# BitNet stage: input tile and inner activations transposed by DMA instead of TensorE and ScalarE

**Trace summary.** How to read it: one execution, slowest core, us unless ns; L and a number is a source line. 1 busy time by engine, 2 the same in 40 slices (tenths; PEclk the granted TensorE clock), 3 DMA queues, 4 the chain that set the end, 5 groups by cost and what they waited for, 6 DMA issues and landing times.

```text
span 1781.0 us, 29956 instructions; the slowest of 8 cores (1769.9 to 1781.0 us)
## 1 busy us (share of the span) xinstructions
PE 1651.2 (93%) x10156; PEld 781.9 (44%) x10156; DVE 1047.7 (59%) x1702; ACT 695.2 (39%) x916; POOL 225.4 (13%) x339
## 2 busy tenths in 40 slices
PE   3799978888888999998999999999999999999997
PEld 1344433344444444443444444444444444444443
DVE  4657755766545667778878756344444444444443
ACT  3446756789989232520402202222222222222221
POOL 2000023422212111121222210000000000000000
PEclk9899989999999999999999999999999999999999
DMA  9748787654576589885775783000000011100000
GB/s 187 171 162 253 227 192 172 171 164 163 166 161 185 169 222 325 254 285 176 216 250 169 237 280 148 1 30 30 30 30 30 30 33 36 36 33 31 24 28 32
DMA packets 82166, 246.73 MB, mean 139 GB/s; under 512 B 10713, under 2 KB 27225, under 8 KB 79074
## 3 DMA queue, kind: packets, MB, share of 16 engines
q1 hardware_dynamic: 61874, 163.01, 29.5%
q0 software_dynamic: 14384, 58.73, 13.3%
q10 hardware_dynamic: 5760, 23.07, 3.8%
HBM read 216.44 MB, written 53.50 MB: 152 GB/s over the span
## 4 chain that ended last, share of the span: by engine, by line
PE 66%; DVE 12%; DMA 9%; issue 6%; ACT 4%; SPq 1%; DVEq 1%; POOL 0%; ACTq 0%; POOLq 0%
PE p_d L755 12%; PE p_g L742 12%; PE p_u L742 12%; PE p_h L649 10%; PE p_mlp L719 6%; ACT b_pt L1223 4%; PE p_ac L556 3%; PE p_st L529 2%; PE p_trd L435 2%; PE p_hj L461 2%; DMA scr_b<-a_bhml 2%; PE p_hj L479 1%; DVE a_tr L845 1%; PE p_mi L599 1%; DMA c_wst<-wgt 1%
## 5 line engine op out<-in xcount | busy, mean ns | idle before, releaser
L1223 ACT ACTIVATE b_pt<-p_st,a_bneg 128x1024 bf16<-128x1024 f32 (+1 forms) x288 | 286.8, 1075 | 51.1 <-PE p_st L529 48.6
L1097 DVE SCALAR_TENSOR_TENSOR d_h<-p_u,g_dcu,d_sg 128x512 f32<-128x512 f32 x128 | 95.9, 749 | 332.2 <-PE p_u L742 317.5
L742 PE MATMUL p_g<-d_wg,d_xqt 128*128 128x512 fp8e4 x1024 | 241.9, 379 | 3.2 <-DVE d_h L1097 1.8
L742 PE MATMUL p_u<-d_wu,d_xqt 128*128 128x512 fp8e4 x1024 | 241.9, 379 | 0.0
L649 PE MATMUL p_h<-c_xn2t,c_w1b 128*128 128x512 bf16 x1024 | 227.8, 384 | 7.2 <-DVE g_wcol L1016 7.1
L755 PE MATMUL p_d<-d_wd,d_hqt 128*128 128x512 fp8e4 x1024 | 231.1, 379 | 0.9 <-ACT d_hqt L1281 0.9
L719 PE MATMUL p_mlp<-c_w2b,c_h1t 128*128 128x512 bf16 x1024 | 225.5, 381 | 0.0
L1309 ACT ACTIVATE d_sg<-p_g,g_dcg 128x512 f32<-128x512 f32 x128 | 88.2, 689 | 310.8 <-PE p_g L742 310.8
L1255 ACT ACTIVATE c_h1t<-p_h,c_cols 128x512 bf16<-128x512 f32 x128 | 88.1, 688 | 273.6 <-PE p_h L649 269.3
L649 PEld LDWEIGHTS p_h<-c_xn2t,c_w1b 128*128 128x128 bf16 x1024 | 100.8, 99 | 129.6 <-issue 14.2
L719 PEld LDWEIGHTS p_mlp<-c_w2b,c_h1t 128*128 128x128 bf16 x1024 | 100.6, 98 | 121.8 <-issue 2.2
(11 more groups left out here) (146 smaller groups left out, 1661.4 us busy)
## 6 DMA issues: line engine op xcount, KB each, us to landing
a_wst<-wgt SPq DMA_DIRECT2D x32, 512.0 KB, 5.1
a_wst<-wut SPq DMA_DIRECT2D x32, 512.0 KB, 5.8
c_wst<-wgt SPq DMA_DIRECT2D x32, 512.0 KB, 6.2
c_wst<-wut SPq DMA_DIRECT2D x32, 512.0 KB, 5.3
c_wst<-wdt SPq DMA_DIRECT2D x32, 512.0 KB, 5.3
scr_w<-c_wq POOLq DMA_DIRECT2D x96, 128.0 KB, 5.0
c_wmc<-wdt ACTq DMA_DIRECT2D x20, 512.0 KB, 6.9
b_xt<-x SPq DMA_DIRECT2D x16, 512.0 KB, 5.1
```

The source lines that it names most:

```text
L742: mm = pe.matmul(p[n % 2][:], s_xqt[t % 2][:, k * 128:(k + 1) * 128], w8[:, k * INNER + oc * 512:k * INNER + (oc + 1) * 512], start=(k == ...
L1097: v.scalar_tensor_tensor(h[:, oc * 512:(oc + 1) * 512], p_u[n % 2][:], s_dcu[:, t:t + 1], s_sg[n % 2][:], ALU.mult, ALU.mult).then_inc(d_h, 1)
L1223: a.activation(s_pt[n % 4][:].rearrange("p (s q) -> p s q", s=2)[:, :, lo:512], p_st[n % 2][:].rearrange("p (s q) -> p s q", s=2)[:, :, lo ...
```

**Timings so far.**

| | us |
|---|---|
| median of 3 runs | 1782.69 (1782.37 to 1783.33) |
| profiled execution, slowest core | span 1781.0 |
| PE busy over the span | 1651.2 (93%) |
| DVE busy | 1047.7 (59%) |
| ACT busy | 695.2 (39%) |
| transposes of `d_hq`, PE, 1110 to 1781 us | 38.9 (x512) |
| copies to `d_hqt`, ACT | 65.5 (x64) |

**Reference program.**

```python
# x: (8, 2048, 1024); per sequence:
x = layernorm(x + attn_block(x))          # attention and a 1024 -> 4096 -> 1024 GELU MLP
# BitNet stage (INNER = 4096)
def bitlinear(x, w):                       # int8-like activations, ternary weights
    s = 127 / clip(max|x| over the row, 1e-5);  xq = clip(round(x * s), -128, 127) / s
    c = 1 / clip(mean|w|, 1e-5);                wq = clip(round(w * c), -1, 1) / c
    return xq @ wq.T
h = silu(bitlinear(x, w_gate)) * bitlinear(x, w_up)   # (2048, 4096)
y = bitlinear(h, w_down)                               # (2048, 1024)
out = layernorm(x + y)
```

**Modification.** The transposes on TensorE, their PSUM use and the copies on ScalarE are gone. The sync queue issues transposing DMAs: one for the input tile, from device memory (`scr_xq`) into `d_xqt`, and four for the quarters of `d_hq` into `d_hqt`, from SBUF to SBUF. The down matmuls wait once, for all four quarters of their tile. VectorE writes a buffer of `d_hq` again when all four turns out of it have landed. The queue's order in round t is: turn of input tile t+1, load of the `x2` tile t, four turns of `d_hq` of tile t-1. SBUF addresses of the other tiles are kept by a pad.

```diff
--- before.py
+++ after.py
@@ -219,7 +219,7 @@
     s_y = [sb(f"d_y{i}", [128, DM], F32, stD) for i in range(2)]
     s_sg = [sb(f"d_sg{i}", [128, 512], F32, stD) for i in range(2)]
     sb("d_pad3", [128, 2048], F32, stD)
-    s_xq = [sb(f"d_xq{i}", [128, DM], BF16, stD) for i in range(2)]
+    sb("d_pad4", [128, 2 * DM], BF16, stD)
     s_xqt = [sb(f"d_xqt{i}", [128, DM], BF16, stD) for i in range(2)]
     p_tr0 = ps("p_trd0", [128, 1024], BF16, stD)
     p_g = [ps("p_g0", [128, 512], F32, stD)]
@@ -267,7 +267,7 @@
     g8_ld = [sem(f"g8_ld{i}") for i in range(2)]; u8_ld = [sem(f"u8_ld{i}") for i in range(2)]
     d8_ld = [sem(f"d8_ld{i}") for i in range(4)]
     dq_ld = [sem(f"dq_ld{i}") for i in range(2)]; dx_ld = [sem(f"dx_ld{i}") for i in range(2)]
-    d_tp = sem("d_tp"); d_tc = sem("d_tc"); d_g = sem("d_g"); d_u = sem("d_u")
+    dh_ld = [sem(f"dh_ld{i}") for i in range(2)]; d_g = sem("d_g"); d_u = sem("d_u")
     d_s = sem("d_s"); d_h = sem("d_h"); d_q = sem("d_q"); d_dn = sem("d_dn")
     e_y = sem("e_y"); e_v = sem("e_v"); e_r = sem("e_r"); e_n = sem("e_n")
     o_st = [sem(f"o_st{i}") for i in range(2)]
@@ -421,14 +421,6 @@
     assert next(_w, None) is None
 
 
-    d_uses = [("x", 0), ("x", 1)]
-    for _t in range(1, NT + 1):
-        d_uses += [("h", _t - 1, g) for g in range(4)]
-        if _t + 1 < NT:
-            d_uses.append(("x", _t + 1))
-    d_no = {use: i for i, use in enumerate(d_uses)}
-
-
     def pe_prog(pe):
         def transpose8(dst, src):
             for c in range(8):
@@ -622,16 +614,6 @@
             tb_take(("xn", t))
             transpose8(p_tb, s_xn2).then_inc(tb_full, 1)
 
-        def d_bank(use):
-            m = d_no[use]
-            if m >= 2:
-                pe.wait_ge(d_tc, m - 1)
-            return p_trd[m % 2]
-
-        def d_trx(t):
-            pe.wait_ge(dq_ld[t % 2], 16 * (t // 2 + 1))
-            transpose8(d_bank(("x", t)), s_xq[t % 2]).then_inc(d_tp, 1)
-
         def c_up(c, ic):
             n = NIC * c + ic
             if n == 0:
@@ -709,8 +691,6 @@
                               s_b2r[:, h2 * 512:(h2 + 1) * 512], start=True, stop=False,
                               skip_group_check=True)
                 for ic in range(NIC):
-                    if t == 15 and ic == 24:
-                        d_trx(0)
                     if t == 0 and ic % 8 == 0:
                         pe.wait_ge(w2_ld[ic // 8], 32)
                     if qs == 0 and (ic == 0 or ic > 28):
@@ -727,10 +707,6 @@
                               skip_group_check=True).then_inc(wd_tot, 1)
 
 
-        def d_trh(t, g):
-            pe.wait_ge(d_q, 4 * t + g + 1)
-            transpose8(d_bank(("h", t, g)), s_hq[t % 2][:, g * 1024:(g + 1) * 1024]).then_inc(d_tp, 1)
-
         def d_gate_up(t, oc):
             n = 8 * t + oc
             if n >= 2:
@@ -745,7 +721,8 @@
                 mm.then_inc(done, 1)
 
         def d_down(t, g):
-            pe.wait_ge(d_tc, d_no[("h", t, g)] + 1)
+            if g == 0:
+                pe.wait_ge(dh_ld[t % 2], 64 * (t // 2 + 1))
             if g == 0 and t:
                 pe.wait_ge(e_y, t)
             if t == 0:
@@ -762,29 +739,14 @@
         pe.wait_ge(c_q, 15)
         for t in range(NT + 1):
             if t < NT:
-                if t:
-                    pe.wait_ge(d_tc, d_no[("x", t)] + 1)
-                else:
-                    pe.wait_ge(d_tc, 1)
+                pe.wait_ge(dq_ld[t % 2], 16 * (t // 2 + 1))
                 for oc in range(8):
-                    if t and oc >= 6:
-                        d_trh(t - 1, oc - 6)
                     d_gate_up(t, oc)
-            else:
-                d_trh(t - 1, 0)
-                d_trh(t - 1, 1)
             if t == 1:
                 pe.wait_ge(c_q, 16)
             if t:
-                d_down(t - 1, 0)
-                d_trh(t - 1, 2)
-                d_down(t - 1, 1)
-                d_trh(t - 1, 3)
-                d_down(t - 1, 2)
-            if t + 1 < NT:
-                d_trx(t + 1)
-            if t:
-                d_down(t - 1, 3)
+                for g in range(4):
+                    d_down(t - 1, g)
 
 
     def dve_prog(v):
@@ -1116,7 +1078,7 @@
             hs = s_h[t % 2][:, q * 1024:(q + 1) * 1024]
             chained(v.tensor_scalar(hs, hs, s_tiny[:, 3:4], MAGIC, ALU.mult, ALU.add))
             if t >= 2:
-                v.wait_ge(d_tp, d_no[("h", t - 2, q)] + 1)
+                v.wait_ge(dh_ld[t % 2], 64 * (t // 2))
             v.tensor_scalar(s_hq[t % 2][:, q * 1024:(q + 1) * 1024], hs, MAGIC, None,
                             ALU.subtract).then_inc(d_q, 1)
 
@@ -1275,17 +1237,6 @@
             ks = slice(k * INNER, (k + 1) * INNER)
             a.dma_start(out=s_wu8[:, ks].bitcast(BF16),
                         in_=scr_w8[1][:, ks].bitcast(BF16)).then_inc(u8_ld[k // 4], 16)
-        def d_ev(use, dst):
-            m = d_no[use]
-            a.wait_ge(d_tp, m + 1)
-            a.activation(dst, p_trd[m % 2][:], AF.Copy).then_inc(d_tc, 1)
-
-        def d_evx(t):
-            if t >= 2:
-                a.wait_ge(d_u, 8 * (t - 1))
-            d_ev(("x", t), s_xqt[t % 2][:])
-
-        d_evx(0)
         a.wait_ge(c_w2, 16)
         for i in range(4):
             ks = slice(i * 8 * DM, (i + 1) * 8 * DM)
@@ -1293,30 +1244,14 @@
                         in_=scr_w8[2][:, ks].bitcast(BF16)).then_inc(d8_ld[i], 16)
 
 
-        def d_evh(t, g):
-            if t >= 2:
-                a.wait_ge(d_dn, t - 1)
-            d_ev(("h", t, g), s_hqt[t % 2][:, g * 1024:(g + 1) * 1024])
-
         for t in range(NT):
             for oc in range(8):
                 n = 8 * t + oc
-                if t and oc >= 6:
-                    d_evh(t - 1, oc - 6)
                 a.wait_ge(d_g, n + 1)
                 if n >= 2:
                     a.wait_ge(d_h, n - 1)
                 a.activation(s_sg[n % 2][:], p_g[n % 2][:], AF.Silu,
                              scale=s_dcg[:, t:t + 1]).then_inc(d_s, 1)
-            if t:
-                d_evh(t - 1, 2)
-                d_evh(t - 1, 3)
-            if t + 1 < NT:
-                d_evx(t + 1)
-        for g in range(4):
-            d_evh(NT - 1, g)
-
-
     def sp_prog(sp):
         def a_load_x(t):
             if t >= 4:
@@ -1483,10 +1418,20 @@
                 c_load_x01(i + 1)
 
 
-        def d_load_xq(t):
+        def d_turn_x(t):
             if t >= 2:
-                sp.wait_ge(d_tp, d_no[("x", t - 2)] + 1)
-            sp.dma_start(out=s_xq[t % 2][:], in_=rows(scr_xq, t)).then_inc(dq_ld[t % 2], 16)
+                sp.wait_ge(d_u, 8 * (t - 1))
+            sp.wait_ge(xq_st, 16 * (t + 1))
+            sp.dma_start(out=s_xqt[t % 2][:].rearrange("p (k n) -> p k n", k=8), in_=rows(scr_xq, t),
+                         transpose=True).then_inc(dq_ld[t % 2], 16)
+
+        def d_turn_h(t, g):
+            sp.wait_ge(d_q, 4 * t + g + 1)
+            if t >= 2 and g == 0:
+                sp.wait_ge(d_dn, t - 1)
+            gs = slice(g * 1024, (g + 1) * 1024)
+            sp.dma_start(out=s_hqt[t % 2][:, gs].rearrange("p (k n) -> p k n", k=8), in_=s_hq[t % 2][:, gs],
+                         transpose=True).then_inc(dh_ld[t % 2], 16)
 
         def d_load_x2(t):
             if t >= 2:
@@ -1495,20 +1440,20 @@
 
         sp.wait_ge(c_w1, 128)
         sp.wait_ge(xq_st, 16 * 12)
-        d_load_xq(0)
-        d_load_xq(1)
+        d_turn_x(0)
+        d_turn_x(1)
         sp.wait_ge(c_w2, 16)
-        sp.wait_ge(xq_st, 16 * 16)
         for i in range(2):
             sp.wait_ge(x2_st[i], 16 * 8)
         d_load_x2(0)
         d_load_x2(1)
-        d_load_xq(2)
-        d_load_xq(3)
-        for t in range(2, NT):
-            d_load_x2(t)
-            if t + 2 < NT:
-                d_load_xq(t + 2)
+        for t in range(1, NT + 1):
+            if 2 <= t + 1 < NT:
+                d_turn_x(t + 1)
+            if 2 <= t < NT:
+                d_load_x2(t)
+            for g in range(4):
+                d_turn_h(t - 1, g)
         for i in range(2):
             sp.wait_ge(o_st[i], 16 * 8)
```

**Effect.** The edit hardly moved the run time (+0.38%).

| | before | after |
|---|---|---|
| median of 4 runs, us | 1782.73 (1782.37 to 1783.33) | 1789.04 (1787.43 to 1789.71) |
| ratio, 95% interval | | 1.0038 (1.0023 to 1.0053) |
| span of the profiled execution, slowest core, us | 1781.0 | 1787.5 |
| from the first down matmul to the last, us, by core | 643.0 on each | 642.3 to 660.1, mean 649.3 |

The kernel became slower by 0.38%, about 6.3 us, where 65 us had been forecast. The stretch in the last row is read from each core's timeline; it holds 14 rounds and the tail, and it is where the change mainly acts. (A round is the gate and up products of one tile and the down products of the tile before.) Its mean grew by 6.3 us.

The account below looks back on a forecast made before the run. The last stage was taken as bound by TensorE: 36 us of transposes leave, but waiting for turns makes a tile 3.8 us longer, 15 times 57 us, with the last tile about 65 us; 1848 us expected, range 1748 to 1985 us.

Parts of the forecast that it names:

- What limits a round: Last stage: bound by TensorE, 43.7 us a tile, 2.25 us of it transposes; over 16 tiles 36 us come off.
- Where the change would wait: Sync queue, last stage: x2 load ahead of four turns waits for d_y; queue free 19.5 us after gate matmuls began.
- T: Last stage, each tile: time for the x2 load and four turns to land, put at 14.2 us.
- 3.8 us for the load to land: Sync queue, last stage: the 512 KB x2 load takes 3.8 us to land, counted in full before the turns.
- four turns at 2.6 us each: Sync queue, last stage: each turn of the inner activations behind the load estimated at 2.6 us, 10.4 us in all.
- The prediction's sum for a tile: Last stage: a tile lasts the longer of 41.4 us and 33.3 + T; 47.5 us forecast, 3.8 us more.
- The way to the other side: Last stage: a turn costs 1.1 us, T near 8 us, 36 us kept, end at 1748 us; faster had chance 0.30.
- The tail: Last tile of the last stage: nothing covers its turns, so some more time may come, in all about 65 us.

**Why the prediction was wrong: the frame held, the load's time was added to that of turns which overlap it.**

**What limits a round.** The prediction took the last stage to be bound by TensorE, at 43.7 us for a tile, of which 2.25 us were transposes. That was right. With the transposes gone and nothing else in the way (the turns, as the transposing transfers are called here, put ahead of the load) the 14 rounds and the tail between the first and the last down matmul take 609.8 us in place of 643.0: 33.2 us less.

**Where the change would wait.** It named the sync queue: the x2 load stands ahead of the four turns, it waits for VectorE's `d_y`, and the down products wait for all four turns, so that only some 8.1 us are covered by gate and up products. The changed kernel shows exactly this chain, with 8.1 us covered and TensorE idle behind them.

**The step that failed is the time from the x2 load's issue to the last turn's landing, T.** It was put at 14.2 us: 3.8 us for the load to land, and only then four turns at 2.6 us each. It is 10.5 us (1420.23 to 1430.72 on the slowest core, 1736.23 to 1746.69 in a later round) and 10.4 us in the median of 112 rounds. The prediction's sum for a tile was 19.5 us until the queue is free, T, and 13.8 us of down products, which is no worse than before up to T = 10.4 us. With the measured 10.5 us it gives 43.8 us against 43.7 before, which is the near tie that was measured; with 14.2 it gave 47.5 us.

The term that was mis-sized is the load's 3.8 us. The queue goes on to the first turn 0.8 us after it issued the load (1420.23 to 1421.03; 0.5 us in the median round), and the load lands while the first turns are issued. That is 3.0 of the 3.7 us. The four turns, from the issue of the first to the landing of the last, took 9.7 us (median 9.8) where 10.4 had been put, so this sum was nearly right, but for another reason: no row of the kernel before held a turn, and 2.6 us for each was a guess. A turn holds the queue for 1.23 us, and 1.3 us lie between one and the next; with the load in flight the second takes 1.94 us. The landing comes once, at the end: 2.8 us with nothing in flight, 5.0 us here.

With the load moved behind the turns (the wait for `d_y` kept), slices of 0.2 us show the data of the four turns one by one. The view of transfers from 1418 to 1426 us of that kernel (DMA share in tenths, then GB/s for each of 40 slices):

```profile
DMA  0000000199997039999407999912999969990489
GB/s 0 0 0 0 0 0 0 38 239 289 288 293 155 8 95 270 287 291 282 88 8 182 289 291 289 228 25 54 250 289 292 289 132 271 266 184 0 184 287 430
```

Each of the first four bursts adds up to about 256 KB, one turn, and lasts about 1 us, 1.3 us from one to the next; what follows from 1424.6 us on is the store and the load. The pitch of the four turns is that of their issue, 1.3 us, and is longer than the moving of the data. The Trainium skill's page "DMA: Bandwidth & Descriptors" (Latency and other measured facts) gives 261 GB/s for transposing transfers on one kernel and more for contiguous ones; these bursts reach 293 GB/s, and over the whole pitch it is 256 KB in 1.3 us, about 200 GB/s.

**The main cause of the outcome.** The 33 us that the transposes gave up were taken by gaps ahead of the down products, because the last of the four turns landed 10.4 us after the queue came free and only 8.1 us of that were covered. TensorE's gaps come to 28 to 38 us on a core, 32.4 us in the mean. Where there is no gap, consecutive groups of matmuls overlap by 0.17 us, so that 14 gaps cost 2.3 us more, 34.7 us. The account for the mean core, from the first down matmul to the last: 643.0 - 33.2 (transposes and the waits tied to them) + 34.7 (gaps) = 644.5; the measured mean is 649.3. The 4.8 us left are the clock: 24 of 112 rounds (14 on each of eight cores) ran their down products in 15.3 to 15.7 us in place of 14.0, which is about 1.6 x 24 / 8 = 4.8 us a core. This cost was not in the prediction.

**What makes the gaps** takes three conditions: the queue is held until `d_y`, the load stands ahead of the turns, and the down products wait for all four. Removing any one took the gaps away, wholly or nearly. With the turns issued ahead of the load, free of the wait for `d_y`, the kernel took 1749.1 us. With the wait kept but the load behind the turns it took 1750.4 us: the last turn is there 7.0 us after `d_y`, and gaps are left in 5 of 112 rounds. With the order unchanged but each quarter of the down products waiting for its own turn it took 1750.9 us, with the last turn as late as before (10.6 us).

**What the load's place costs** is 3.6 us, from the end of `d_y` to the last landing (10.6 us in the round of the changed kernel, 7.0 us in one of the kernel with the load behind the turns). It is made up of three parts: 0.69 us until the first turn is issued, 0.75 us more from there to the issue of the fourth, and 2.2 us in the landing of the fourth (5.0 against 2.8). This last and largest part is not the load's own: it had landed 1.1 us before the fourth turn was issued. The output store was in flight instead, issued at 1425.48 against 1425.72 for the turn. It comes 5.3 us after `d_y` in both kernels; the delay of 1.4 us by the load puts the fourth turn behind it. That the store slows this turn is argued from these times, which agree in all 112 rounds; a kernel with the store alone moved was not run.

The run with the load moved also says something of the wait: alone, with nothing in front of the turns, it costs almost nothing and leaves about 1 us of reserve. These 3.6 us made the difference of 38 us because they put each of 14 rounds 2.3 us over its cover, with the clock on top.

**The way to the other side** that the prediction gave was a turn as cheap as a plain copy, 1.1 us, T near 8 us and 1748 us. No kernel showed that: the pitch is 1.3 us, and with the load in front T was 10.4 us or more. That the three kernels without the gaps end at 1749 to 1751 us confirms the limit set by TensorE, not this price of a turn. The changed kernel landed on the break-even itself, T of 10.4 to 10.5 us against 10.4, where the prediction had given no change a chance of 0.04.

**The tail.** The last tile was expected to add some us, since nothing covers its turns. It did not: they were issued and landed while the down products of the tile before ran. Those two sets of down products, with all between them, took 29.6 us (1.7 of them a wait for `d_y`) in place of 31.5 us.

**What to carry to other kernels.**

When an operation moves from an engine to a queue, cost it as the issue pitch from the first transfer to the last plus one landing, take that landing from a row with the same neighbours in flight, and start from the moment at which the queue is free, not that at which the data are ready. Then set that against the work that covers it in a single round: near the break-even, the order of two transfers on the queue, or one wait in place of four, decides over every round at once. Keep transfers that nobody is waiting for behind those that somebody is.

**What was not expected of the hardware.**

- **A 256 KB turn between two SBUF tiles** holds its queue for 1.23 us and lands 2.7 to 2.9 us after issue with nothing else in flight. Issued up to 2.2 us behind a 512 KB load it landed in 4.1 to 4.5 us, and beside a 512 KB store of another queue in 4.8 us (medians of the eight cores; up to 6.1). The Trainium skill's page "DMA: Bandwidth & Descriptors" (Rules for kernel authors) says that a transpose next to ordinary DMAs needs nothing. That is about safety: in time the neighbours cost this kernel 1.6 us on the median landing.
- **A gap can cost twice.** After 24 of the 112 gaps the granted clock fell to its lower level while the down products started (0.58 in the mean of 1431 to 1434 us) and they took some 1.6 us longer; after the others, like that at 1702.50, it stayed at 1.00. The 24 gaps were 2.1 to 3.9 us long, the others 0.5 to 3.3 us. Which of the two happens is not settled by these runs. Without gaps it never happened in this stretch.
- **The first turn out of device memory landed late.** At the entry into the stage, while weights of the stage and stores are in flight, the first input turn took 17.35 us to land on the slowest core of the changed kernel (10.8 to 17.4 us by core), where the first plain load before had taken 11.09 us (8.9 to 12.6). TensorE waited 5.1 us for it there, where it had waited 2.4 us before, and 15.5 us on one core of the kernel with the load behind the turns, where it took 28.3 us. In the steady part such a turn lands in 3.4 us. The chain of waits of the changed kernel at the entry:

```profile
1040.91 17.35 DMA d_xqt<-scr_xq
1058.27 0.24 issue
1058.51 3.57 PE p_g L718 x8
```

Whether the difference to the plain load comes from the turning or from the moment at which it was issued was not tried.
